# Macaron layer stack: the first mixture's rows added beside attention, past keys placed by ScalarE, another order in the entry loop

## Chip, cores and metric

The kernel runs on one core of one Trainium2 chip, as one launch. The metric is device time in microseconds (us), the median over runs; lower is better.

## The reference, cut to what matters

`x` holds 16 entries of 256 rows with 128 features (4096 rows). Six sublayers are added to it in turn:

```python
x = x + 0.5 * ffn(layernorm(x), k0, k1, k2, s0, s1, s2)
x = x + linear_attention(layernorm(x), ...)
x = x + 0.5 * ffn(layernorm(x), k0, k1, k2, s0, s1, s2)
x = x + 0.5 * mixture(layernorm(x), ...)     # first mixture: 8 experts, 2 per row
x = x + recurrent_attention(layernorm(x), ...)
x = x + 0.5 * mixture(layernorm(x), ...)     # second mixture

def recurrent_attention(h, past, ...):       # 16 heads of 8 features, entries of 256 rows
    output = lin(merge(softmax(q @ k.T * SCALE) @ v), Wo, bo)
    rq, rk, rv = lin(output, Wrq, brq), lin(past, Wrk, brk), lin(past, Wrv, brv)
    rctx = merge(softmax(rq @ rk.T * SCALE) @ rv).mean(over the 2 past states)
    gate = sigmoid(lin(concat([output, rctx]), Wg, bg))
    return output * (1 - gate) + rctx * gate

def mixture(xf, ...):
    topw, sel = top_k(xf @ Wr + br, 2)
    topw = softmax(topw)
    return sum over the 2 chosen experts of topw * (gelu(xf @ W1[e] + b1[e]) @ W2[e] + b2[e])
```

## The kernel before

`x` stays in SBUF as 32 tiles of 128 rows; four tiles are a chunk (8 chunks), two tiles an entry (16 entries). The parts follow each other: the front (both dense layers and linear attention), the first mixture (`moe_*` with `moe_a`), attention (`att_*`), the second mixture (`moe_*` with `moe_b`) and the output.

**The end of a mixture.** Expert results are scattered into the DRAM tensor `mixed`. When all are there, `moe_sync` reads them back chunk by chunk into `b.yl`, which has room for two chunks, so that chunk c waits until chunk c-2 is added. `moe_vector` adds each chunk to `x` with eight `scalar_tensor_tensor` (L871) and, in the first mixture, takes `bn_stats` of its four tiles (L880). Then `stats_vector` and `stats_scalar` make mean and 1/sd of all 32 tiles at once (L58 to L76, L84), and `normalise` (L89) makes the input `b.xn` of the first entry.

**Attention** is a software pipeline over entries. The events of a step are a list that all engines walk: `unit` (scores of two heads, TensorE L1232, exponential on ScalarE L1359), `max` (score columns for the row maximum, TensorE L1207, VectorE L1533), `turn` (L1213, L1354), `pv` (L1247), `save` (L1340), `flip` (L1254; L1560 to L1570), and the projections of the next entry: `norm` (L89), `prep x`, `prep k`, `prep q` (L1272), whose results are split by ScalarE and VectorE (L1347, L1552), drafted to DRAM and staged back by SyncE (L1409, L1413), and placed per head group by GpSimd (`place`, L1497, L1500). `mid out` (L1290, L1385) and `mid rq` make the query for the past states, `fin` the gate and the mix, `route` the routing of finished entries for the second mixture. Each engine takes its events in the order of the list. `max`, `flip` and the projections share three PSUM banks (`s_free`), `unit`, `turn` and some others two pairs of banks (`st_free`).

`run_prologue` prepares entry 0 and the past keys and values. `run_steps` then makes three opening steps (here step 0: own and prep; step 1: own, mid and prep; step 2: own, mid, rec and prep), 12 turns of a hardware loop, and four closing steps. The loop's body has its own order: `FULL_AT` and `ONCE_AT` give each event a position, 100 for each unit. The other steps are made by rules in `step_order`.

The past keys are masked per head into `k_rec` (in `wide`): VectorE does it in the prologue with 16 `tensor_scalar` of 96x512 (L1541), and at the end of step 0 it writes the 32 selector rows with one copy of 32x8192 (L1546). ScalarE writes the selector rows of `k_own` ahead of the prologue (L1389).

Of the kernel before, what the change touches and what calls it, by code (L numbers as in the profile page):

```python
# [23 lines left out]
P = 128  # L24
# [3 lines left out]
CT = 4  # L28
# [22 lines left out]
def stats_vector(v, nc, b, s, layer):  # L51

    done = s["stats"]
    n = 0
    mean, diff, var, sd, r, t = (b.ln[:, k, :] for k in range(6))
    even, odd = b.bn[:, :, 0:3], b.bn[:, :, 3:6]
    v.wait_ge(b.bn_done, TILES * (layer + 1))
    nc.vector.tensor_tensor(mean, even[:, :, 1], odd[:, :, 1], ALU.add).then_inc(done, 1)  # L58
    nc.vector.tensor_tensor(diff, even[:, :, 1], odd[:, :, 1], ALU.subtract).then_inc(done, 1)
    nc.vector.tensor_tensor(var, even[:, :, 2], odd[:, :, 2], ALU.add).then_inc(done, 1)  # L60
    v.wait_ge(done, 3)
    nc.vector.tensor_scalar(mean, mean, 0.5, None, ALU.mult).then_inc(done, 1)
    nc.vector.tensor_tensor(diff, diff, diff, ALU.mult).then_inc(done, 1)
    nc.vector.tensor_scalar(var, var, 1.0 / C, LN_EPS, ALU.mult, ALU.add).then_inc(done, 1)
    v.wait_ge(done, 6)
    nc.vector.scalar_tensor_tensor(var, diff, 0.25, var, ALU.mult, ALU.add).then_inc(s["var"], 1)
    v.wait_ge(s["sd"], 1)
    nc.vector.reciprocal(r, sd).then_inc(done, 1)
    v.wait_ge(done, 7)
    nc.vector.tensor_tensor(t, r, r, ALU.mult).then_inc(done, 1)  # L70
    v.wait_ge(done, 8)
    nc.vector.tensor_tensor(t, t, var, ALU.mult).then_inc(done, 1)
    v.wait_ge(done, 9)
    nc.vector.tensor_scalar(t, t, -0.5, 1.5, ALU.mult, ALU.add).then_inc(done, 1)
    v.wait_ge(done, 10)
    nc.vector.tensor_tensor(r, r, t, ALU.mult).then_inc(done, 1)  # L76
    v.wait_ge(done, 11)


def stats_scalar(act, nc, b, s, layer):  # L80

    nc.scalar.activation(b.warm[0:1, layer:layer + 1], b.ident[0:1, 0:1], ACT.Sqrt)
    act.wait_ge(s["var"], 1)
    nc.scalar.activation(b.ln[:, 3, :], b.ln[:, 2, :], ACT.Sqrt).then_inc(s["sd"], 1)  # L84


def normalise(nc, b, out, tile):

    return nc.vector.tensor_scalar(out, b.x[:, tile, :], b.ln[:, 0, tile], b.ln[:, 4, tile],  # L89
                                   ALU.subtract, ALU.mult)  # L90


STATS_SEMS = ["stats", "var", "sd"]
# [8 lines left out]
            "row_index", "bt_full", "bt_ready", "z_full", "z_gelu", "h_used", "y_out", "sent_0", "sent_1", "sent_2", "sent_3", "back_0", "back_1", "mixed",  # L102
# [8 lines left out]
DEPTH = 4  # L111
RING = 4
# [9 lines left out]
              "sent_2": 320, "sent_3": 288, "back_0": 8 * NCH, "back_1": 8 * NCH, "mixed": CT * NCH, "x_added": NCH,  # L122
# [517 lines left out]
def moe_sync(sp, nc, b, s):  # L640
# [114 lines left out]
def moe_vector(v, nc, b, s, stats):  # L755
# [1216 lines left out]
```

## Time and profile before

| | us |
|---|---|
| runs | 1644.17, 1646.55, 1646.8 (median 1646.55) |
| the profiled execution, its own time | 1649.55 |
| the span of its profile | 1647.7 |
| busy in the span: TensorE / VectorE / ScalarE / GpSimd | 1403.1 / 1040.0 / 890.7 / 592.1 |
| mean granted TensorE clock | 0.932 of full speed |

The span runs from the first to the last instruction of one execution; its own time holds 1.85 us more around it. Busy shares are means over stages with different limits, so a change in one stage is read from the rows of that stage.

### The profile page before, as it was taken

Reading aid. Unit: us, or ns where it says so; the run is one execution under the profiler, and the core shown is the slowest. Engines: PE = TensorE matmul, PEld = TensorE weight load, DVE = VectorE, ACT = ScalarE, POOL = GpSimd, SP = SyncE. Lnnn points to the kernel's source line nnn. Section 1 sums busy time; section 2 is a strip of 40 time slices with the busy share of each in tenths; the row PEclk is TensorE's granted clock in tenths of the full one; section 3 lists DMA queues with packets and bytes.
Section 4 is the critical chain, followed back from the end, with each engine's and each line's share of the span. In section 5 each row is a group of like instructions: output and inputs, shape, how many; then the busy total and the mean of one; then the engine's idle time right before and its main releaser. Section 6 shows DMA issues by size and latency. Waiting matters only on the chain.

```text
span 1647.7 us, 33493 instructions
## 1 busy us (share of the span) xinstructions
PE 1403.1 (85%) x9970; PEld 1065.8 (65%) x9970; DVE 1040.0 (63%) x2961; ACT 890.7 (54%) x1551; POOL 592.1 (36%) x1101
## 2 busy tenths in 40 slices
PE   5999999299953679999999999999999998659990
PEld 4788777299952346666666666666666665459990
DVE  4666688422235547778887888887888877532224
ACT  4656656155532336666666666666666656425550
POOL 2443155545532222224422342424332422225551
PEclk9999999599985779999999999999999999879995
DMA  8500001277743111110111011110111000047765
GB/s 283 229 1 1 1 27 39 73 221 227 228 134 115 33 49 49 49 46 16 54 48 54 22 38 48 54 45 16 53 49 54 23 8 24 7 143 222 227 206 155
DMA packets 94846, 138.79 MB, mean 84 GB/s; under 512 B 13956, under 2 KB 71820, under 8 KB 92707
## 3 DMA queue, kind: packets, MB, share of 16 engines
q1 hardware_dynamic: 84050, 120.27, 23.4%
q0 software_dynamic: 9088, 16.88, 2.9%
q8 instruction: 45, 0.74, 0.2%
q10 hardware_dynamic: 1616, 0.53, 0.1%
q14 instruction: 47, 0.38, 0.1%
HBM read 88.66 MB, written 50.79 MB: 85 GB/s over the span
## 4 chain that ended last, share of the span: by engine, by line
PE 70%; DVE 12%; issue 5%; DMA 5%; ACT 3%; POOL 2%; SPq 1%; DVEq 1%; ACTq 0%; POOLq 0%
PE banks L1207 11%; PE banks L1247 10%; PE banks L1232 9%; PE banks L706 8%; PE banks L716 8%; PE banks L271 3%; PE banks L272 3%; DVE m_rec L1533 2%; PE banks L1254 2%; PE banks L1213 2%; DVE m_own L1533 2%; DVE x L871 2%; DMA shared<-mixed 2%; PE banks L1272 1%; POOL sorted L494 1%
## 5 line engine op out<-in xcount | busy, mean ns | idle before, releaser
L1359 ACT ACTIVATE work<-banks 128x1024 f32<-128x1024 f32 x384 | 383.7, 1025 | 131.9 <-PE banks L1232 130.4
L1533 DVE TENSOR_REDUCE m_rec<-banks 128x2 fp32r<-128x512 f32 x512 | 334.8, 684 | 65.7 <-PE banks L1207 65.3
L1500 POOL TENSOR_SCALAR parts<-shared,headmask 96x256 fp32r<-96x256 f32 x256 | 117.6, 474 | 367.0 <-DMA shared<-draft_k 259.0
L745 ACT ACTIVATE work<-banks,work 128x256 f32<-128x256 f32 x312 | 148.0, 474 | 183.2 <-PE banks L706 183.1
L1207 PE MATMUL banks<-wide,q_rec 96*128 96x512 f32 x512 | 226.7, 455 | 5.4 <-DVE m_rec L1533 5.0
L676 POOL DMA_INDIRECT mixed<-shared,row_index x156 | 153.3, 983 | 167.1 <-DVE shared L846 135.1
L716 PEld LDWEIGHTS banks<-work 128*128 128x128 f32 x1248 | 187.2, 191 | 15.7
L1533 DVE TENSOR_REDUCE m_own<-banks 128x2 fp32r<-128x512 f32 x256 | 167.0, 685 | 39.3 <-PE banks L1207 39.2
L1232 PE MATMUL banks<-q_rec,wide 128*128 128x256 f32 x1024 | 180.5, 299 | 10.4 <-ACT w_raw L1385 5.1
L706 PE MATMUL banks<-xn,work 128*128 128x256 f32 x624 | 188.4, 387 | 0.0
L716 PE MATMUL banks<-work 128*128 128x128 f32 x1248 | 188.2, 274 | 0.0
L1232 PEld LDWEIGHTS banks<-q_rec,wide 128*128 128x128 f32 x1024 | 149.0, 192 | 28.6 <-ACT w_raw L1385 8.9
L833 DVE COPY xn<-banks 128x256 f32<-128x256 f32 x78 | 33.1, 425 | 208.9 <-PE banks L697 208.9
L1207 PE MATMUL banks<-parts,q_own 96*128 96x512 f32 x256 | 118.0, 480 | 38.3 <-DVE m_own L1533 24.4
L1247 PE MATMUL banks<-work,v_rec 128*32 128x256 f32 x2048 | 138.9, 388 | 1.6 <-ACT pvs L1340 1.6
L1207 PEld LDWEIGHTS banks<-wide,q_rec 96*128 96x128 f32 x512 | 96.6, 190 | 66.2 <-DVE m_rec L1533 44.5
L505 DVE SCALAR_TENSOR_TENSOR parts<-banks,parts 128x512 fp32r<-128x512 f32 x128 | 84.1, 687 | 69.9 <-ACT parts L354 69.8
L1461 POOL DMA_INDIRECT sorted<-xb,slot x64 | 64.0, 999 | 171.8 <-DVE slot L1648 157.1
L271 PE MATMUL banks<-parts,k 128*128 128x512 f32 x256 | 107.4, 420 | 0.6 <-DVE parts L505 0.6
L354 ACT ACTIVATE parts<-banks 128x512 fp32r<-128x512 f32 x128 | 71.3, 594 | 63.2 <-PE banks L272 59.9
L272 PE MATMUL banks<-parts,k 128*128 128x512 f32 x256 | 100.6, 393 | 0.0
L706 PEld LDWEIGHTS banks<-xn,work 128*128 128x128 f32 x624 | 97.8, 196 | 1.3
(290 smaller groups left out, 2385.8 us busy)
## 6 DMA issues: line engine op xcount, KB each, us to landing
work<-in_experts SPq DMA_DIRECT2D x78, 578.0 KB, 4.0
sorted<-shared SPq DMA_DIRECT2D x16, 1032.0 KB, 16.9
xb<-sorted SPq DMA_DIRECT2D x78, 129.0 KB
shared<-mixed SPq DMA_DIRECT2D x16, 512.0 KB, 3.9
shared<-draft_k SPq DMA_DIRECT2D x48, 128.0 KB, 2.6
shared<-draft_q SPq DMA_DIRECT2D x48, 128.0 KB, 2.6
shared<-draft_rq SPq DMA_DIRECT2D x48, 128.0 KB, 2.6
draft_k<-splits SPq DMA_DIRECT2D x16, 256.0 KB, 2.0
```

Of the source, the lines that this page charges most:

```text
L271: pe.matmul(bank[:, e, :], w, b.h_hi[:, k, :], start=k == 0, stop=False)
L272: mm = pe.matmul(bank[:, e, :], w, b.h_lo[:, k, :], start=False, stop=k == HB - 1)
L676: nc.gpsimd.indirect_dma_start(b.mixed[:, :], bass.IndirectOffsetOnAxis(ap=b.row_index[:, n % DEPTH, h:h + 1], axis=0), b.yrow[:, n % DEPT ...
L706: pe.matmul(bank[:, m, 0:SLOTS], b.wb[:, n % DEPTH, P * m:P * m + P], b.bt[:, n % 2, :], start=True, stop=True).then_inc(s["z_full"], 1)
L716: mm = pe.matmul(bank[:, BLK_Y[n % 2], P * half:P * half + P], b.h[:, n % 2, k, P * half:P * half + P], b.wb[:, n % DEPTH, 512 + P * k:512 ...
L745: nc.scalar.activation(b.h[:, n % 2, m, :], bank[:, m, 0:SLOTS], ACT.Gelu, bias=b.wb[:, n % DEPTH, 1024 + m:1025 + m]).then_inc(s["z_gelu" ...
L1207: pe.matmul(out_s, lhs, rhs, start=True, stop=True).then_inc(s["s_full"], 1)
L1232: mm = pe.matmul(bank[:, st + n // 2, SEQ * (n % 2):SEQ * (n % 2) + SEQ], lhs, rhs, start=True, stop=True)
L1247: mm = pe.matmul(bank[32 * j:32 * j + 32, PV_BANK, 0:SEQ], val, b.p[:, first + j // 2, at:at + SEQ], start=t == 0, stop=t == BT - 1)
L1359: nc.scalar.activation(b.p[:, k.slot("unit", P_SLOTS), :].rearrange("p (a n) -> p a n", a=2), bank[:, st:st + 2, :], ACT.Exp, scale=SCALE) ...
L1500: ins = nc.gpsimd.tensor_scalar(b.k_own[0:QK, 4 * g + h, :], b.k_parts[:, g, 0:SEQ], b.headmask[0:QK, h:h + 1], 1.0, ALU.mult, ALU.mult)
L1533: nc.vector.reduce_max(cols[:, t, at:at + 2 * step:step], src.rearrange("p (a n) -> p a n", a=2), AX.X).then_inc(s["s_free"], 1)
```

## The change

1. **Rows of the first mixture.** `b.yl` now lies in `wide` and holds all eight chunks. In the first mixture SyncE reads back three chunks, then goes on to attention, and reads the other five after the first entry's `q` is staged (event `back`). The adding is a function `combine`, called by events `comb`: chunk 0 first of all in the prologue, chunks 1 and 2 later in it, chunks 3 to 6 in step 0, chunk 7 in step 1. In the second mixture all eight reads are issued one behind the other, and the adding is as before.
2. **Statistics.** `stats_vector` and `stats_scalar` are gone. After each chunk VectorE makes `bn_stats` and `bn_aggr`, and GpSimd makes shift and scale for four tiles with eight small instructions (event `stat`). `normalise` becomes multiply, add.
3. **Past keys.** They are projected first in the prologue, staged into `k1`'s room, and placed by ScalarE in step 1 in four events (`place past`): each a copy of 32x2048 selector rows and four activations of 96x512 with a scale from `headmask`. They wait until all chunks are added, since `wide` holds the chunks until then.
4. **The loop's order**: other numbers in `FULL_AT` and `ONCE_AT`.

```diff
 (moe_sync)
-    for c in range(NCH):
-        if c > 1:
-            sp.wait_ge(*s.at("x_added", c - 1))
-        sp.dma_start(b.yl[:, c % 2, :, :], back[c]).then_inc(s[f"back_{c % 2}"], 16)
+    for c in range(NCH if s.turn == 1 else FIRST_BACK):
+        sp.dma_start(b.yl[:, c, :, :], back[c]).then_inc(s[f"back_{c}"], 16)
...
 (ONCE_AT, two of its 21 lines; of FULL_AT's 8 lines all change)
-    ("norm", "x", 0): 10,
+    ("norm", "x", 0): 255,
-    ("mid", "rq", 0): 335,
+    ("mid", "rq", 0): 198,
...
 (step_order)
+    if own and not mid:
+        for g in range(NG):
+            side[g, 1] += [("comb", "x", 3 + g, 0, 0), ("stat", "x", 3 + g, 0, 0)]
+    elif own and not rec:
+        side[0, 0] += [("comb", "x", 3 + NG, 0, 0), ("stat", "x", 3 + NG, 0, 0)]
+        for g, at in enumerate(((1, 1), (2, 0), (2, 1), (3, 0))):
+            side[at] += [("place", "past", g, 0, 0)]
...
 (run_prologue)
-    events = [("prep", kind, 0, 0, 0) for kind in ("x", "k", "q")]
-    events += [("past", "k", 0, 0, 0), ("prep", "v", 0, 0, 0), ("past", "v", 0, 0, 0)]
+    events = [("comb", "x", 0, 0, 0), ("stat", "x", 0, 0, 0), ("norm", "first", 0, 0, 0), ("past", "k", 0, 0, 0)]
+    events += [("prep", kind, 0, 0, 0) for kind in ("x", "k", "q")]
+    events += [("back", "x", c, 0, 0) for c in range(FIRST_BACK, NCH)]
+    events += [("comb", "x", 1, 0, 0), ("prep", "v", 0, 0, 0), ("past", "v", 0, 0, 0)]
+    events += [("comb", "x", 2, 0, 0)]
+    events += [("stat", "x", c, 0, 0) for c in (1, 2)]
     events += [("place", kind, g, 0, 0) for g in range(NG) for kind in ("k", "q")]
     events += maxima("next", 0) + [("turn", "next", 0, 0, 0)]
-    events += [("place", "past", g, 0, 0) for g in range(NG)]
...
 (att_scalar)
+    def place_past(g):
+        heads = slice(4 * g, 4 * g + 4)
+        if g == 0:
+            act.wait_ge(s["staged_past"], STAGE_DMAS * 16)
+            act.wait_ge(moe["x_added"], NCH)
+        nc.scalar.copy(b.k_rec[QK:P, heads, :].rearrange("p h (a n) -> p (h a) n", a=PAST),
+                       b.sel[QK:P, NH + 4 * PAST * g:NH + 4 * PAST * (g + 1), None].to_broadcast([32, 4 * PAST, SEQ])
+                       ).then_inc(s["sel_rec"], 1)
+        for h in range(4):
+            ins = nc.scalar.activation(b.k_rec[0:QK, 4 * g + h, :], b.past_parts[:, g, :], ACT.Copy,
+                                       scale=b.headmask[0:QK, h:h + 1])
+        ins.then_inc(s["placed_past"], 1)
...
 (att_vector)
+        elif what == "comb":
+            combine(v, nc, b, moe, g)
+            v.wait_ge(*moe.at("x_added", g + 1))
+            for j in range(CT):
+                nc.vector.bn_stats(b.bn[:, g * CT + j, :], b.x[:, g * CT + j, :]).then_inc(s["a_bn"], 1)
+            v.wait_ge(s["a_bn"], CT * g + CT)
+            for j in range(CT):
+                nc.vector.bn_aggr(b.mv[:, g * CT + j, :], b.bn[:, g * CT + j, :]).then_inc(s["a_mv"], 1)
```

VectorE between the first mixture and the first score columns: before, the end of the adding, eight times the pair L871 and L880 in all, then the statistics (L58 to L76), the normalising (L89) and the splits of k, q and past (L1552).

```order
537 L871 SCALAR_TENSOR_TENSOR x<-shared,rt,x 128x128 x8
538 L880 BN_STATS bn<-x 128x6 x4
539 L58 TENSOR_TENSOR ln<-bn 128x32
...
550 L76 TENSOR_TENSOR ln<-ln 128x32
551 L1513 MEMSET running 128x8
552 L1516 TENSOR_SCALAR bg<-bg 128x1
553 L89 TENSOR_SCALAR xn<-x,ln 128x128 x2
554 L1552 SCALAR_TENSOR_TENSOR splits<-banks,bk,splits 128x256
555 L1552 SCALAR_TENSOR_TENSOR splits<-banks,bq,splits 128x256
556 L1552 SCALAR_TENSOR_TENSOR splits<-banks,brk,splits 128x512
557 L1533 TENSOR_REDUCE m_own<-banks 128x2 x4
558 L1541 TENSOR_SCALAR wide<-work,headmask 96x512 x16
```

The same place of the changed kernel (its L836 is the adding, L53 the normalising, L1558 the splits, L1536 the maxima):

```order
525 L836 SCALAR_TENSOR_TENSOR x<-wide,rt,x 128x128 x8
526 L1542 BN_STATS bn<-x 128x6 x4
527 L1545 BN_AGGR mv<-bn 128x2 x4
528 L53 TENSOR_SCALAR xn<-x,ln 128x128 x2
529 L1558 SCALAR_TENSOR_TENSOR splits<-banks,brk,splits 128x512
530 L1558 SCALAR_TENSOR_TENSOR splits<-banks,bk,splits 128x256
531 L1558 SCALAR_TENSOR_TENSOR splits<-banks,bq,splits 128x256
532 L836 SCALAR_TENSOR_TENSOR x<-wide,rt,x 128x128 x8
533 L1542 BN_STATS bn<-x 128x6 x4
534 L1545 BN_AGGR mv<-bn 128x2 x4
```

One chunk instead of eight stands ahead of the first normalising, the past split ahead of k and q, and the 16 placings are gone from VectorE.

ScalarE in step 1, from the split of q on: before, the save and the exponentials (L1359) follow.

```order
290 L1347 ACTIVATE splits<-banks,bq 128x256
291 L1340 COPY pvs<-banks 128x256
292 L1359 ACTIVATE work<-banks 128x1024 x2
293 L1354 CAST q_own<-banks 32x256
294 L1340 COPY pvs<-banks 128x256
```

The changed kernel there (L1338 is the exponential, L1304 the selector rows, L1308 the masked past keys):

```order
287 L1328 ACTIVATE splits<-banks,bq 128x256
288 L1304 CAST wide<-sel 32x2048
289 L1308 ACTIVATE wide<-k,headmask 96x512 x4
290 L1321 COPY pvs<-banks 128x256
291 L1338 ACTIVATE work<-banks 128x1024
292 L1304 CAST wide<-sel 32x2048
293 L1308 ACTIVATE wide<-k,headmask 96x512 x4
294 L1338 ACTIVATE work<-banks 128x1024
295 L1335 CAST q_own<-banks 32x256
296 L1304 CAST wide<-sel 32x2048
297 L1308 ACTIVATE wide<-k,headmask 96x512 x4
```

Four such blocks of five instructions now stand between the split of q and the last exponential of the step.

VectorE at the head of the loop's body: before, the normalising (L89) comes first, ahead of the flip (L1560 to L1570), the maxima and the gate (L1578 to L1584).

```order
645 L89 TENSOR_SCALAR xn<-x,ln 128x128
...
647 L89 TENSOR_SCALAR xn<-x,ln 128x128
...
649 L1533 TENSOR_REDUCE m_own<-banks 128x2
...
651 L1560 RECIPROCAL inv<-banks 128x8
...
659 L1533 TENSOR_REDUCE m_own<-banks 128x2 x2
...
667 L1584 SCALAR_TENSOR_TENSOR y<-y,kept 128x256
```

The changed kernel there (L1558 is the split of rq, L1590 the gate's last instruction):

```order
637 L1566 RECIPROCAL inv<-banks 128x8
...
643 L1536 TENSOR_REDUCE m_own<-banks 128x2
...
647 L1536 TENSOR_REDUCE m_own<-banks 128x2
...
649 L1558 SCALAR_TENSOR_TENSOR splits<-banks,brq,splits 128x256
...
657 L1590 SCALAR_TENSOR_TENSOR y<-y,kept 128x256
...
659 L53 TENSOR_SCALAR xn<-x,ln 128x128
```

The flip comes first, the split of rq comes ahead of the gate, and the normalising behind it.

## Rows read from the trace of the kernel before

**Rows 1.** Stages: us, busy of each engine, clock, DMA share, GB/s.
```profile
572.40:614.10 41.70, 29.91 (x154) 17.67 (x155) 23.06 (x39) 14.27 (x24) 10.46 (x25) 0.80 0.15 48
720.06:1357.59 637.53, 600.50 (x4906) 412.09 (x4906) 519.84 (x1299) 413.83 (x655) 215.41 (x472) 0.99 0.12 40
```

**Rows 2.** Timeline, end of the first mixture: start, us, engine, what, [idle before, releaser].
```profile
485.37 2.31 DVE L871 SCALAR_TENSOR_TENSOR x<-shared,rt,x 128x128 f32<-128x128 f32 x8 [9.21 <-DMA shared<-mixed]
...
509.84 0.87 DVE L880 BATCH_NORM_STATS2 bn<-x 128x6 f32<-128x128 f32 x4
...
512.20 3.60 ACT L1389 CAST parts<-sel 32x4096 fp32r<-32x4096 f32 x1
...
513.91 0.59 DVE L89 TENSOR_SCALAR xn<-x,ln 128x128 f32<-128x128 f32 x2
```

**Rows 3.** VectorE's aggregate by source line; GpSimd's timeline of one chunk's statistics in the front.
```profile
L1596 DVE BATCH_NORM_AGGREGATE mv<-bn x32: 181/182/185, 679.8 to 1437.1; 128x2 f32<-128x6 f32 x32
...
12.77 0.24 POOL L440 TENSOR_SCALAR ln<-mv 128x4 f32<-128x4 f32 x1 [11.87 <-DVE mv L525]
...
15.66 0.20 POOL L453 TENSOR_TENSOR ln<-ln 128x4 f32<-128x4 f32 x1
```

**Rows 4.** Timeline of the prologue.
```profile
518.63 0.33 SPq L1409 DMA_DIRECT2D draft_k<-splits  x1
...
525.91 0.43 SPq L1409 DMA_DIRECT2D draft_past<-splits  x1
...
528.86 2.34 PE L1207 MATMUL banks<-parts,q_own 96*128 96x512 f32 x4 [5.05 <-POOL q_own L1497]
...
529.27 1.25 SPq L1413 DMA_DIRECT2D work<-draft_past  x3
```

**Rows 5.** Timeline of steps 0 and 1, VectorE and the context's transpose.
```profile
535.09 6.42 DVE L1541 TENSOR_SCALAR wide<-work,headmask 96x512 fp32r<-96x512 f32 x16 [2.94 <-DMA work<-draft_past]
...
547.07 2.49 DVE L1533 TENSOR_REDUCE m_own<-banks 128x2 fp32r<-128x512 f32 x4 [2.66 <-PE banks L1207]
...
562.93 2.49 DVE L1533 TENSOR_REDUCE m_own<-banks 128x2 fp32r<-128x512 f32 x4 [4.52 <-PE banks L1207]
...
572.33 4.42 DVE L1546 CAST wide<-sel 32x8192 fp32r<-32x8192 f32 x1
572.45 0.41 PE L1286 MATMUL banks<-ident,w_raw 128*128 128x128 f32 x2 [0.65 <-DVE w_raw L1566]
...
583.36 0.48 DVE L1552 SCALAR_TENSOR_TENSOR splits<-banks,brq,splits 128x256 fp32r<-128x256 f32 x1 [3.45 <-ACT splits L1347]
```

**Rows 6.** Timeline of ScalarE, prologue and step 1.
```profile
520.12 0.69 ACT L1347 ACTIVATE splits<-banks,brk 128x512 fp32r<-128x512 f32 x1 [1.23 <-PE banks L1258]
...
588.84 0.47 ACT L1347 ACTIVATE splits<-banks,bq 128x256 fp32r<-128x256 f32 x1 [0.75 <-PE banks L1272]
...
600.88 1.02 ACT L1359 ACTIVATE work<-banks 128x1024 f32<-128x1024 f32 x1 [5.20 <-PE banks L1232]
```

**Rows 7.** Normalising by source line (ns min/median/max), then timeline at one turn's head.
```profile
L89 DVE TENSOR_SCALAR xn<-x,ln x32: 331/344/1690, 513.9 to 1252.4; 128x128 f32 x24, 128x128 f32<-128x128 f32 x8
...
1036.86 1.83 POOL L1500 TENSOR_SCALAR parts<-shared,headmask 96x256 fp32r<-96x256 f32 x4
1037.80 1.65 DVE L89 TENSOR_SCALAR xn<-x,ln 128x128 f32 x2 [0.47 <-issue]
1040.10 0.50 PE L1207 MATMUL banks<-parts,q_own 96*128 96x512 f32 x1 [1.12 <-DVE m_own L1533]
1041.68 0.74 PE L1232 MATMUL banks<-q_rec,wide 128*128 128x256 f32 x4 [0.42 <-ACT w_raw L1385]
```

**Rows 8.** Chain that ended last, and VectorE's timeline, at the end.
```profile
1615.17 4.43 DMA shared<-mixed
...
1624.27 4.42 DMA shared<-mixed
...
1641.32 2.32 DVE L871 SCALAR_TENSOR_TENSOR x<-shared,rt,x 128x128 f32<-128x128 f32 x8 [0.70 <-DMA shared<-mixed]
```

More of the change, by code:

```diff
@@ L47 @@
     pass
[L51 to L84, printed above, removed]
 def normalise(nc, b, out, tile):
-    return nc.vector.tensor_scalar(out, b.x[:, tile, :], b.ln[:, 0, tile], b.ln[:, 4, tile],
-                                   ALU.subtract, ALU.mult)
-STATS_SEMS = ["stats", "var", "sd"]
+    return nc.vector.tensor_scalar(out, b.x[:, tile, :], b.ln[:, 4, tile], b.ln[:, 0, tile],
+                                   ALU.mult, ALU.add)
 MOE_SEMS = ["xn_ready", "picked", "hot", "counted",
@@ L121 @@
               "z_full": HB * NBLK, "z_gelu": HB * NBLK, "h_used": HB * NBLK, "y_out": NBLK, "sent_0": 320, "sent_1": 320,
-              "sent_2": 320, "sent_3": 288, "back_0": 8 * NCH, "back_1": 8 * NCH, "mixed": CT * NCH, "x_added": NCH,
+              "sent_2": 320, "sent_3": 288, **{f"back_{c}": 16 for c in range(NCH)}, "mixed": CT * NCH, "x_added": NCH,
               "rt": 4, "rt_diff": NCH, "rt_exp": 1}
@@ L913 @@
-    "flip": (105, 525, 780, 1025, 1125, 1380, 1625, 1725, 1980, 2225, 2325, 2425),
-    "place": (940, 1540, 2150, 2460)}
-ONCE_AT = {
-    ("norm", "x", 0): 10,
-    ("mid", "out", 0): 120,
-    ("fin", "ctx", 0): 125,
-    ("prep", "x", 0): 335,
-    ("fin", "gate", 0): 210,
-    ("mid", "rq", 0): 335,
+    "own_max": ((81, 110, 127, 162), (756, 820, 835, 862), (1225, 1368, 1390, 1417), (1831, 1920, 1990, 2062)),
+    "rec_max": ((273, 320, 378, 443, 468, 527, 530, 605), (905, 927, 928, 1048, 1105, 1120, 1123, 1225), (1493, 1520, 1533, 1631, 1686, 1701, 1711, 1798), (2105, 2120, 2128, 2243, 2305, 2320, 2330, 2335)),
@@ new lines @@
+    "own_turn": (311, 923, 1523, 2123),
+    "rec_turn": (718, 1343, 1930, 2360),
+    "save": (335, 542, 745, 950, 1139, 1316, 1642, 1794, 1940, 2153, 2327, 2363),
+    "pv": (310, 522, 722, 922, 1122, 1310, 1510, 1722, 1903, 2117, 2322, 2355),
+    "flip": (13, 582, 780, 945, 1237, 1368, 1570, 1830, 1968, 2127, 2352, 2438),
+    "place": (651, 1515, 2223, 2380)}
+ONCE_AT = {
+    ("norm", "x", 0): 255,
+    ("mid", "out", 0): 138,
+    ("fin", "ctx", 0): 173,
+    ("prep", "x", 0): 395,
+    ("fin", "gate", 0): 242,
+    ("mid", "rq", 0): 198,
@@ L922 @@
     ("fin", "mix", 0): 610,
     ("prep", "k", 0): 615,
-    ("prep", "q", 0): 740,
-    ("fin", "mix", 1): 1135,
-    ("route", "stat", 0): 1140,
-    ("keep", "out", 0): 1145,
-    ("route", "turn", 0): 1735,
-    ("route", "logits", 0): 1810,
-    ("route", "pick", 0): 1815,
-    ("route", "mark", 0): 1820,
-    ("route", "rank", 0): 2085,
-    ("route", "send", 0): 2090,
-    ("own", "ctx", 0): 2352,
-    ("prep", "v", 0): 2350,
-    ("route", "sent", 0): 2352}
+    ("prep", "q", 0): 648,
+    ("fin", "mix", 1): 1197,
@@ L939, in full_order @@
+    ("route", "stat", 0): 1268,
+    ("keep", "out", 0): 1355,
+    ("route", "turn", 0): 1565,
+    ("route", "logits", 0): 1702,
+    ("route", "pick", 0): 1720,
+    ("route", "mark", 0): 1769,
+    ("route", "rank", 0): 1917,
+    ("route", "send", 0): 1977,
+    ("own", "ctx", 0): 2359,
+    ("prep", "v", 0): 2331,
+    ("route", "sent", 0): 2396}
 def full_order():
@@ L1103, in count_event @@
             k.add("summed", int(kind == "rec" and u == 1))
-    elif what in ("keep", "norm", "place"):
+    elif what in ("keep", "norm", "place", "comb", "stat", "back"):
         pass
@@ L1325, in att_tensor, with att_scalar @@
     run_steps(pe, k, body)
-def att_scalar(act, nc, b, s, layer):
+def att_scalar(act, nc, b, s, moe):
     bank = b.banks
-    stats_scalar(act, nc, b, s, layer)
     act.sem_inc(s["st_free"], ST_SLOTS)
     k = Counts()
+    def place_past(g):
[10 more added lines that the diff above has]
+        ins.then_inc(s["placed_past"], 1)
     def body(what, kind, g, u, t, e):
-        if what in ("max", "pv", "flip", "keep", "norm", "place", "route"):
+        if what == "place" and kind == "past":
+            place_past(g)
+            return
+        if what in ("max", "pv", "flip", "keep", "norm", "place", "route", "comb", "stat", "back"):
             return
```

116 lines of the change are left out of this document (62 added, 54 removed).

## The prediction

> **What bounds the kernel now.** I read the stage table first. In the loop TensorE is busy 600.5 of 637.5 us, and the stretch is twelve turns of 53.1 us [rows 1]: what a turn can win is about the 3 us that TensorE idles in it. In step 1 TensorE is busy 29.9 of 41.7 us at a clock of 0.80 [rows 1]: there chains of transfers and single waits decide, and whatever leaves such a chain is won whole. Next I read the timeline where the first mixture ends: VectorE adds chunk after chunk from 485.37 and attention's first instruction starts at 513.91 [rows 2], with TensorE idle throughout. Then come the prologue and the two opening steps event by event [rows 4, 5, 6], one head of a turn [rows 7] and the end [rows 8].
>
> **The change part by part.**
>
> *Ahead of the first normalising.* Before: 28.5 us, from 485.37 to 513.91 [rows 2]. After: one adding of 2.31, its bn_stats to about 3.1 us [rows 2], four aggregates of 0.18 with one wait, 0.7, then eight instructions on GpSimd, which took 15.86 - 12.77 = 3.1 us in the front [rows 3]: 7.0 us with a semaphore hop. Gain 21.5. The 3.60 us copy on ScalarE, which held the first xT copy to 515.8 [rows 2], can now run earlier, since ScalarE no longer waits for the variance: gain 0.4.
>
> *The rest of the prologue.* The past split now stands ahead of k on VectorE and SyncE. Before, k's draft was issued 4.7 us after the normalising began (518.63 - 513.91). The past draft took 3.4 us to its staging (525.91 to 529.27), and the staging landed about 4.5 us behind its last issue, 530.5 to 535.1 [rows 4, 5]. So k's draft leaves 1.5 us later and its data stand in line behind 768 KB of staging, some 2.7 us more. Chunks 1 and 2 (3.8 us each on VectorE: 3.1 and 0.7) and their statistics end about 16 us behind the normalising, when GpSimd could first place k's group anyway. The first score columns came 15.0 us after the normalising (528.86 - 513.91 [rows 2, 4]); I put them at 19. Loss 4.2; bounds 1.5 (issue alone) and 7 (staging and GpSimd's queue both in full).
>
> *Step 0.* VectorE's 16 placings ran 6.42 us behind a wait of 2.94, ahead of maxima that TensorE waited for [rows 5]: gain 6.3. Four chunks of 3.8 us come in. Chunk 3 stands ahead of the maxima at 547.07, where VectorE idled 2.66: 1.1 lost. Chunk 4 stands behind the split of q, chunk 5 ahead of the maxima at 562.93, in an idle of 4.52 and the chain of transfers that ends there: 0.5 together. Chunk 6 stands between the flips, where only some 2 us are idle, and delays the context's transpose at 572.45 by 1.7. Net gain 3.0; bounds 6 (all four hidden) and a loss of 5 (if they are stretched by GpSimd's placing, below).
>
> *Step 1.* The selector copy of 4.42 us at 572.33 goes from VectorE, which it held to 576.75; the context's transpose was at 572.45 [rows 5], and the next scores and maxima can follow it by about 2 us, so the maxima gain 2.0 of the 2.3 between. Chunk 7 fits in the 3.45 us that VectorE idled ahead of the split of rq [rows 5]. ScalarE takes over the placing behind the split of q (588.84 + 0.47 = 589.3). A block is a 32x2048 copy, half of the 3.60, and four activations of 96x512 with a scale from memory. The nearest row with such an operand and 512 columns took 0.69 [rows 6], about 0.6 where they overlap: 1.8 + 4 x 0.6 = 4.2, four blocks 16.8. Between them stand two exponentials of 1.02 and three short copies of 0.4, 3.2. The last exponential, and the first maxima over past keys, start at 589.3 + 16.8 + 3.2 = 609.3 instead of 600.88 [rows 6]. ScalarE's idle there (5.20 in that row alone) is used up first and is in this sum. Loss 8.4; bounds 6 (blocks of 3.7) and 10 (no overlap, 4.6).
>
> The row of 0.69 is longer than the copy of equal width. The Trainium skill, ScalarE: Activation LUTs, section "What ACT_TABLE_LOAD costs", says why: 186 ns and 0.833 ns a column with immediate operands, some 93 ns more for each operand read per partition, and an overlap of 93 ns back to back. By it an estimate of one placing is 0.71, 0.61 in a row, and the sum stays where the row puts it.
>
> *The end.* Before, reading back waited for the adding, so that the eight chunks took from 1615.17 to 1643.64, with 4.43 for the first and further transfers of 4.42 in the chain [rows 8]. With all reads issued at once only the first is waited for: 4.43 + 8 x 2.32 = 23.0 instead of 28.5. Gain 5.4; bounds 6 and 2 (if the reads share bandwidth so that chunks land slower than 2.3 us apart).
>
> *The loop.* At the head of a turn the normalising of two tiles stands first on VectorE: 0.47 of issue and 1.65 us. Alone the two took 0.59; the row by line has a median of 344 ns and a longest of 1690 [rows 2, 7]. It runs while GpSimd places the last group (1036.86 to 1038.7). TensorE then idles 1.12 for a maximum, and 0.42 for mid out [rows 7]. In the new order the flip and maxima come first and the normalising behind the gate, where GpSimd is done (route's rank and send also come a good unit earlier, so that placing ends earlier). The 1.12 goes, of the 0.42 half; against it the gate on TensorE and prep x come close behind what they wait for, about 0.5. The rest is permuted with the same counts: 24 units, 48 maxima, 12 pv. I see no reason for either sign there and take 0. Gain 1.0 a turn, 12.0 in all; bounds 2.5 (most of the idle) and a loss of 0.5.
>
> For the normalising: the Trainium skill, SBUF — State Buffer, section "Who interferes with whom", says VectorE and GpSimd share one pair of ports under an exclusive lock, and that VectorE takes it in 2-port modes and, for reads, with two SBUF inputs. The first agrees with 1.65 against 0.59. The second speaks against this change: the adding has two SBUF inputs; see the last rival.
>
> **The sum.** -21.5 - 0.4 + 4.2 - 3.0 - 2.0 + 8.4 - 5.4 - 12.0 = -31.7. The profiled execution took 1649.55 (span 1647.7), so I expect 1617.9 for one like it. The median of the runs shown lies 3.0 lower, at 1646.55: 1614.9, that is 1615.
>
> **The rivals.**
> - *The new order is worth nothing* (within 0.4 a turn). For it: TensorE is busy 94% and a stall removed in one place may come back at the next wait. Against: the 1.12 has one plain cause. Time 1646.6 - 19.7 = 1627. Chance 0.2.
> - *More is won*: 1.8 us or more a turn, or ScalarE's blocks cost half since part of them runs under waits. Time about 1600. Chance 0.15.
> - *The adding is slowed by GpSimd* in step 0. If each of the 24 adding instructions of chunks 4 to 6 waits as one normalising did ((1.65 - 0.59) / 2 = 0.5 us), VectorE loses up to 12 us there; perhaps half shows, since GpSimd idles for staged data most of the step. Time 1621 with the loop's gain. Chance 0.1. This is what that rule of the SBUF page would do here.
> - *Not faster: VectorE's gate blocks the banks.* In the new body VectorE waits for the gate's tanh, does three gate instructions and then the normalising ahead of any maximum of group 1. If the tanh is late by an exponential (1.02) and the normalising still meets GpSimd (2.1), VectorE frees no bank for some 5 us while TensorE has 3 free banks and about 3 us of other work. Price near 2 us a turn at the worst place, and the same again if prep x waits behind it. It decides from a net loss of 1.6 us a turn (19.7 / 12): 1646 and more. Against: placing by GpSimd is done by then. Chance 0.06.
>
> My forecast as summed, 1606 to 1622, has 0.49. The range is 1601 to 1632, reaching to the first three rivals and leaving out the ends, 2 in 10. A measurement here tells 0.2%, 3.3 us, from no change. Faster by more than that 0.92, within it 0.03, slower 0.05.
>
> **What would show it.** In the changed profile: the first normalising 7 us after the first adding starts; first maxima about 19 us behind it; no VectorE block over wide; in step 1 ScalarE busy without a gap from the split of q to the last exponential, nearly 20 us; turns of 52.1 us, with the normalising at 0.6 and no 1 us idle ahead of the third maximum; at the end eight additions without a wait. I am wrong if turns do not shorten, if the adding instructions grow beyond 0.3 us, or if prep x or the first maxima over past keys wait much longer than summed.

## The result, and the profile after

| | before | after |
|---|---|---|
| median of the runs taken together, us | 1645.92 | 1600.82 |
| lowest and highest of 4 runs each | 1644.17, 1646.8 | 1594.93, 1603.44 |
| ratio, 95% interval | | 0.9733, 0.9714 to 0.9752 |
| span of the profile | 1647.7 | 1597.7 |
| VectorE / ScalarE busy | 1040.0 / 890.7 | 1010.0 / 911.3 |

The kernel is 2.7% faster, some 45 us, where 31.7 were summed. The forecast was 1615; the median lies 0.2 us below the lower end of the range (1601), less than its own runs differ by, in the case called *more is won*. The two spans differ by 50.0 us, 5 more than the medians, since the profiled execution before was 3.6 us above its median and the one after 1.4 below. I split the spans at the same events in both traces; a step ends where TensorE starts to transpose its context (L1286 before, L1252 after). Each row is the after length minus the before length.

| stretch | forecast | measured |
|---|---|---|
| start to first adding | 0 | -1.1 |
| first adding to first normalising | -21.5 | -21.7 |
| from there to first score columns | -0.4 + 4.2 | +3.3 |
| from there to the end of step 0 | -3.0 | +1.8 |
| step 1 | -2.0 + 8.4 | +9.3 |
| step 2 | 0 | -1.6 |
| 12 turns and their seams | -12.0 | -32.2 |
| closing steps and second mixture | 0 | -0.4 |
| last adding | -5.4 | -7.4 |
| sum | -31.7 | -50.0 |

The timeline of the changed kernel where attention starts; it answers [rows 2, 4].

```profile
484.26 2.31 DVE L836 SCALAR_TENSOR_TENSOR x<-wide,rt,x 128x128 f32<-128x128 f32 x8 [9.01 <-DMA wide<-mixed]
...
491.11 0.60 DVE L53 TENSOR_SCALAR xn<-x,ln 128x128 f32<-128x128 f32 x2 [3.21 <-POOL ln L1470]
...
505.30 1.25 SPq L1396 DMA_DIRECT2D shared<-draft_q  x3
...
506.34 1.85 POOL L1506 TENSOR_SCALAR parts<-shared,headmask 96x256 fp32r<-96x256 f32 x4
...
508.86 0.39 POOL L1503 CAST q_own<-shared 96x256 fp32r<-96x256 f32 x1 [0.67 <-DMA shared<-draft_q]
...
509.40 2.34 PE L1173 MATMUL banks<-parts,q_own 96*128 96x512 f32 x4 [7.94 <-POOL q_own L1503]
```

The first normalising starts 6.85 us after the first adding (7.0 forecast), and the first score columns 18.3 us behind it (19 forecast).

The table by stretch: step 1 and the loop with two closing steps; it answers [rows 1] (us, busy PE, PEld, DVE, ACT, POOL, clock, DMA share, GB/s).

```profile
554.70:606.20 51.50, 33.82 (x156) 19.10 (x156) 22.43 (x55) 31.73 (x45) 17.14 (x44) 0.70 0.12 39
707.56:1315.30 607.74, 594.59 (x4907) 410.11 (x4907) 502.55 (x1302) 418.99 (x656) 215.24 (x472) 1.00 0.13 42
```

The loop stretch took 607.74 for 637.53 before, with the same work (4907 matmuls for 4906). TensorE now idles 13.2 us in it for 37.0, and it is 5.9 us less busy for the same count, at a clock of 1.00 for 0.99. In step 1 the clock is 0.70 for 0.80.

Normalising by source line and, from the timeline, a head of a turn; they answer [rows 7].

```profile
L53 DVE TENSOR_SCALAR xn<-x,ln x32: 337/341/347, 491.1 to 1217.3; 128x128 f32 x24, 128x128 f32<-128x128 f32 x8
...
806.57 0.39 POOL L1503 CAST q_rec<-shared 96x256 fp32r<-96x256 f32 x1
806.60 0.74 PE L1198 MATMUL banks<-q_own,parts 128*128 128x256 f32 x4 [0.52 <-ACT q_rec L1335]
...
808.10 0.22 DVE L1576 TENSOR_TENSOR w_raw<-w_raw,rec_tmp 128x64 f32<-128x64 f32 x1
808.25 2.48 DVE L1536 TENSOR_REDUCE m_own<-banks 128x2 fp32r<-128x512 f32 x4
...
813.39 0.60 DVE L53 TENSOR_SCALAR xn<-x,ln 128x128 f32 x2
```

GpSimd's last placing of the turn ends at 806.96, ahead of the addition of L1576 and of the maxima. No normalising takes over 347 ns; the longest was 1690. The four maxima follow without a wait.

Step 0 and step 1, timeline of VectorE, of ScalarE and, in one row, of TensorE; they answer [rows 5, 6].

```profile
529.94 2.44 DVE L836 SCALAR_TENSOR_TENSOR x<-wide,rt,x 128x128 f32<-128x128 f32 x8
532.41 0.87 DVE L1542 BATCH_NORM_STATS2 bn<-x 128x6 f32<-128x128 f32 x4
533.32 0.38 DVE L1545 BATCH_NORM_AGGREGATE mv<-bn 128x2 f32<-128x6 f32 x4
533.62 2.45 DVE L1536 TENSOR_REDUCE m_own<-banks 128x2 fp32r<-128x512 f32 x4
534.33 0.80 PE L1173 MATMUL banks<-parts,q_own 96*128 96x512 f32 x1 [3.76 <-DVE m_own L1536]
...
539.78 3.08 DVE L836 SCALAR_TENSOR_TENSOR x<-wide,rt,x 128x128 f32<-128x128 f32 x8
...
571.59 1.89 ACT L1304 CAST wide<-sel 32x2048 fp32r<-32x2048 f32 x1
573.51 2.56 ACT L1308 ACTIVATE wide<-k,headmask 96x512 fp32r<-96x512 f32 x4
...
593.26 1.00 ACT L1338 ACTIVATE work<-banks 128x1024 f32<-128x1024 f32 x1
```

Chunk 4 of the adding stands directly ahead of four maxima, with no wait between them, and TensorE waits 3.76 us for the first of these maxima. The last exponential of step 1 starts 21.7 us behind the first block of past keys, with ScalarE busy all the way (20.0 forecast).

The end, timeline of VectorE; it answers [rows 8].

```profile
1577.06 17.89 DVE L836 SCALAR_TENSOR_TENSOR x<-wide,rt,x 128x128 f32<-128x128 f32 x64 [9.22 <-DMA wide<-mixed]
```

The eight additions are one run of 17.89 us, where they had taken 24.0 us between waits.

### The profile page after: what moved, and what is told of

Read it like the earlier page. It is cut to its first block, busy times and chain, and to the rows that moved or that the text cites. A ratio compares the mean times of both kernels' runs of the same rounds, so it can differ in the third digit from the quotient of the medians.

```text
span 1597.7 us, 33564 instructions
## 1 busy us (share of the span) xinstructions
PE 1404.4 (88%) x9970; PEld 1066.3 (67%) x9970; DVE 1010.0 (63%) x2964; ACT 911.3 (57%) x1568; POOL 613.5 (38%) x1165
## 4 chain that ended last, share of the span: by engine, by line
PE 78%; DVE 8%; ACT 4%; issue 3%; POOL 3%; DMA 3%; SPq 1%; ACTq 0%; POOLq 0%; DVEq 0%
PE banks L1173 12%; PE banks L1213 12%; PE banks L1198 11%; PE banks L666 9%; PE banks L676 8%; PE banks L233 3%; PE banks L234 3%; PE banks L1220 3%; DVE m_rec L1536 2%; PE banks L1179 2%; DVE x L836 2%; PE banks L1238 2%; ACT work L1338 2%; POOL sorted L456 1%; PE banks L657 1%
## 5 line engine op out<-in xcount | busy, mean ns | idle before, releaser
L1338 ACT ACTIVATE work<-banks 128x1024 f32<-128x1024 f32 x384 | 383.3, 1024 | 128.2 <-PE banks L1198 124.5
L1536 DVE TENSOR_REDUCE m_rec<-banks 128x2 fp32r<-128x512 f32 x512 | 331.9, 683 | 65.3 <-PE banks L1173 63.8
L1173 PE MATMUL banks<-wide,q_rec 96*128 96x512 f32 x512 | 216.7, 454 | 8.7 <-ACT wide L1308 6.9
L1536 DVE TENSOR_REDUCE m_own<-banks 128x2 fp32r<-128x512 f32 x256 | 164.2, 684 | 28.3 <-PE banks L1173 28.2
L1198 PE MATMUL banks<-q_rec,wide 128*128 128x256 f32 x1024 | 176.7, 295 | 5.3 <-ACT q_rec L1335 3.0
L1173 PEld LDWEIGHTS banks<-wide,q_rec 96*128 96x128 f32 x512 | 92.7, 190 | 65.9 <-DVE m_rec L1536 36.9
L1173 PE MATMUL banks<-parts,q_own 96*128 96x512 f32 x256 | 109.7, 472 | 16.7 <-DVE m_own L1536 8.6
L1198 PE MATMUL banks<-q_own,parts 128*128 128x256 f32 x512 | 95.4, 311 | 11.5 <-ACT q_rec L1335 6.3
```

Of the source, the lines that this page charges most:

```text
L1173: pe.matmul(out_s, lhs, rhs, start=True, stop=True).then_inc(s["s_full"], 1)
L1198: mm = pe.matmul(bank[:, st + n // 2, SEQ * (n % 2):SEQ * (n % 2) + SEQ], lhs, rhs, start=True, stop=True)
L1338: nc.scalar.activation(b.p[:, k.slot("unit", P_SLOTS), :].rearrange("p (a n) -> p a n", a=2), bank[:, st:st + 2, :], ACT.Exp, scale=SCALE) ...
L1536: nc.vector.reduce_max(cols[:, t, at:at + 2 * step:step], src.rearrange("p (a n) -> p a n", a=2), AX.X).then_inc(s["s_free"], 1)
```

## The experiments

A turn below is the distance between two starts of mid out in one profile, as a mean over the same eleven intervals: 53.34 before, 50.48 after. Each ratio is against the kernel before, measured beside it on the same chip. The length of an opening step, counted as in the table above, is less sure than that of a turn: with the same instructions in it, step 1 took 40.0 to 42.2 us in the profiles of the kernel before and its five variants, and 50.4 to 52.6 in those of the changed kernel and three of its variants.

**First question: what of the gain is the loop's order, what the normalising's place, what the end?** Theory: the normalising beside GpSimd's placing. Four kernels.

The kernel before with the normalising alone moved:

```diff
-    ("norm", "x", 0): 10,
+    ("norm", "x", 0): 255,
```

> The kernel before with one number changed: the normalising in the loop's body stands at 255 instead of 10, behind the gate. Theory 1 (the loop's gain is the normalising, which no longer meets GpSimd's placing and no longer stands ahead of the maxima): turns of 53.3 us fall to about 51, the two normalisings take 0.7 instead of 1.65 to 1.94, ratio about 0.985. Theory 2 (the gain is spread over the whole table): turns fall by no more than 1.1 us, ratio 0.992 to 1.0. If GpSimd is the cause of the length, the normalising is short in either case.

Measured: 1626.28, ratio 0.9886 (0.9849 to 0.9924), turns 51.42, the longest normalising 346 ns. One number gives 19 us, and two thirds of what a turn gains. This edit takes away the overlap and changes the place at once; the second question parts them.

The kernel before with all of the new `FULL_AT` and `ONCE_AT`, and the changed kernel with the old ones (the same edit the other way):

> The kernel before with both tables of the loop's order taken from the changed kernel, and nothing else. If the order alone makes the loop's gain: turns of 50.5 us as in the changed kernel, 32 us less in all, ratio 0.980 to 0.982. If it needs the other parts (statistics on other buffers, past keys placed elsewhere): less, above 0.985.

Measured: 1615.06, ratio 0.981 (0.9775 to 0.9845), turns 50.47.

> The changed kernel with the old tables of the loop's order. If the parts add up: turns of 53.3 us, 32 us slower than the changed kernel, ratio to the kernel before 0.990 to 0.993 (8.9 us won ahead of the loop and 7 at the end). The forecast on record had these parts at 19.7 us, ratio 0.988.

Measured: 1632.81, ratio 0.9916 (0.9885 to 0.9947), turns 52.95. The two parts of the change add up within their intervals: 0.0190 for the order and 0.0084 for the rest make 0.0274, beside 0.0267 for the whole. So the order is worth some 31 us, and the adding, the statistics and the past keys together 14.

The kernel before with room for eight chunks and all reads issued at once:

```diff
-        if c > 1:
-            sp.wait_ge(*s.at("x_added", c - 1))
-        sp.dma_start(b.yl[:, c % 2, :, :], back[c]).then_inc(s[f"back_{c % 2}"], 16)
+        sp.dma_start(b.yl[:, c, :, :], back[c]).then_inc(s[f"back_{c}"], 16)
```

> The kernel before with room for eight chunks and all reads of mixed issued one behind the other, in both mixtures; the adding and the statistics as before. Theory: only the end gains, 6 to 7 us (the adding runs without a wait, 24.0 to about 18 us, and the output's transfers start earlier), ratio 0.996. The first mixture gains nothing or 0.2 us, as VectorE hardly waited there. Rival: transfers share bandwidth so that the first chunk lands later, and the gain is under 4 us.

Measured: 1637.08, ratio 0.9953 (0.9933 to 0.9972). The last adding is one run of 17.89 us here too. Behind the first, each chunk was there before VectorE had added the one ahead of it.

**Second question: does the place of the normalising count, or the overlap? And what do the opening steps cost?** Four kernels.

The changed kernel with the normalising back at 10:

```diff
-    ("norm", "x", 0): 255,
+    ("norm", "x", 0): 10,
```

> The changed kernel with the normalising put back to the head of the loop's body (10 instead of 255), the rest of the new tables kept. There routing's rank and send come earlier, so GpSimd's placing should be over when the turn begins. Theory 1 (the overlap with GpSimd is what cost): the normalising takes 0.7 also here and turns stay within 0.5 us of 50.5, within 6 us of the changed kernel. Rival (its place ahead of the maxima is what cost): turns rise by 1 us or more, 12 us or more in all, though it is short. If GpSimd is still placing at the head, it takes 1.65 or more and the run decides nothing between the two.

Measured: 1601.07, ratio 0.974 (0.9722 to 0.9758), turns 50.45. From its timeline, the head of a turn:

```profile
757.21 1.83 POOL L1506 TENSOR_SCALAR parts<-shared,headmask 96x256 fp32r<-96x256 f32 x4
759.00 0.39 POOL L1503 CAST q_own<-shared 96x256 fp32r<-96x256 f32 x1
759.34 0.39 POOL L1503 CAST q_rec<-shared 96x256 fp32r<-96x256 f32 x1
759.82 0.62 DVE L53 TENSOR_SCALAR xn<-x,ln 128x128 f32 x2 [0.48 <-issue]
```

The placing is over at 759.73, and the normalising first in the turn takes 0.62 and costs nothing. It was the overlap, and not the place.

The changed kernel with the same past-key blocks in the same places, but on VectorE:

```diff
-            ins = nc.scalar.activation(b.k_rec[0:QK, 4 * g + h, :], b.past_parts[:, g, :], ACT.Copy, scale=b.headmask[0:QK, h:h + 1])
+            ins = nc.vector.tensor_scalar(b.k_rec[0:QK, 4 * g + h, :], b.past_parts[:, g, :], b.headmask[0:QK, h:h + 1], None, ALU.mult)
```

> The changed kernel with the same four blocks of past keys in step 1 placed by VectorE instead of ScalarE (copy of 32x2048, four multiplications of 96x512 each). VectorE idles 3.3, 6.0, 3.2 and 7.7 us in step 1, and its 16 multiplications and selector copy took 6.4 and 4.4 us before. Theory: ScalarE's 18 us chain is gone and the gap from step 1's mid out to step 2's falls from 48.3 to 40 to 43 us, ratio to the changed kernel 0.995. Rival: VectorE's blocks meet GpSimd's placing and stand ahead of maxima, and 3 us or less are won.

Measured: 1599.12, ratio 0.9723 (0.9704 to 0.9743), where the kernel with the normalising at 10, measured beside it, took 1601.07. Step 1 takes 50.4 us, within the scatter of the 50.4 to 52.6 with ScalarE, and the distance from step 1's mid out to step 2's is 49.2 us and not 40 to 43. So some 2 us may be won and not 8; the rival held. VectorE's timeline in this kernel shows why:

```profile
573.09 1.22 DVE L1535 CAST wide<-sel 32x2048 fp32r<-32x2048 f32 x1
574.35 1.67 DVE L1539 TENSOR_SCALAR wide<-k,headmask 96x512 fp32r<-96x512 f32 x4
575.94 2.48 DVE L1520 TENSOR_REDUCE m_own<-banks 128x2 fp32r<-128x512 f32 x4
```

The block is 2.9 us for ScalarE's 4.45 (the three behind it, beside GpSimd, 3.4 to 3.8), but it stands ahead of maxima that TensorE waits for: 3.06 us until the first of them.

The changed kernel with chunks 3 to 6 a unit earlier in the list, which puts them behind the maxima instead of ahead of them:

```diff
-            side[g, 1] += [("comb", "x", 3 + g, 0, 0), ("stat", "x", 3 + g, 0, 0)]
+            side[g, 0] += [("comb", "x", 3 + g, 0, 0), ("stat", "x", 3 + g, 0, 0)]
```

> The changed kernel with chunks 3 to 6 of step 0 added right behind the maxima of their group, where VectorE then idled 3.3 us for the flip, instead of behind the turn of the same group. Theory (a chunk ahead of maxima is in the chain, since TensorE's next unit waits for these maxima; a chunk behind them is beside the unit, the exponential and the save): step 0 gets 4 to 6 us shorter. Rival (VectorE's work in step 0 is a sum that must be done anyway): within 2 us.

Measured: 1592.79, ratio 0.9693 (0.9672 to 0.9713). Step 0 ends 62.7 us behind the first adding, for 70.9. Both are counted to the end of the transposes. So the chunks were not covered where they stood.

Both edits together:

> Both of the last two edits in the changed kernel. If they add up: 10 us or more below the changed kernel, about 1590.

Measured: 1591.02, ratio 0.9676 (0.9654 to 0.9697). This is the fastest kernel of the study, 10 us under the changed one. Step 1 takes 48.8 us, where each edit alone left it at 50.4 and 51.1. The difference between the two best kernels is within their intervals.

**Third question: what is the other third of the loop's gain, and the 3.3 us of the prologue?** Four kernels.

The kernel before with six positions of the routing moved (the first and the last shown):

```diff
-    ("route", "turn", 0): 1735,
+    ("route", "turn", 0): 1565,
...
-    ("route", "send", 0): 2090,
+    ("route", "send", 0): 1977,
```

> The kernel before, with only the six positions of the routing (turn 1735 to 1565, logits, pick, mark, rank, send 2090 to 1977) moved to the new ones; the normalising keeps its place 10, and all of attention's rows theirs. The new tables together give 2.9 us a turn in the kernel before (1615), and the normalising's place alone gave 1.9 (1626). Theory 1, the routing's short steps stand in the chain that ends a turn, and earlier they are out of it: about 1 us a turn, 1632. Rival, they are hidden where they stand and the rest of the gain is in the order of the attention's own rows: within 3 us of before, 1644.

Measured: 1640.17, ratio 0.9964 (0.9946 to 0.9982), turns 52.72. The normalising is short again (at most 349 ns), though its place is the old one, since GpSimd's last placing is now over 0.5 us or more before it starts. But turns are of three lengths, 51.3 (four), 52.7 (three) and 54.2 (four). The timeline of a long one says what took the normalising's place:

```profile
762.90 2.09 DVE L1570 TENSOR_TENSOR w_raw<-w_raw,rec_tmp 128x64 f32<-128x64 f32 x1
763.05 1.84 POOL L1500 TENSOR_SCALAR parts<-shared,headmask 96x256 fp32r<-96x256 f32 x4
764.91 1.27 DVE L1533 TENSOR_REDUCE m_rec<-banks 128x2 fp32r<-128x512 f32 x2
...
765.57 1.83 POOL L1500 TENSOR_SCALAR parts<-shared,headmask 96x256 fp32r<-96x256 f32 x4
766.11 0.19 DVE L1560 RECIPROCAL inv<-banks 128x8 f32<-128x8 f32 x1
```

And its table by stretch, a long turn, a short one, and 3 us before and after 767 in the long one:

```profile
718.90:773.20 54.30, 51.59 (x412) 34.88 (x412) 44.10 (x110) 35.06 (x56) 18.68 (x41) 0.97 0.13 41
827.20:878.60 51.40, 49.81 (x412) 34.28 (x412) 42.45 (x111) 34.78 (x56) 18.66 (x41) 1.00 0.14 43
764.00:767.00 3.00, 1.58 (x9) 0.99 (x8) 2.97 (x6) 0.11 (x1) 3.00 (x8) 1.00 0.00 0
767.00:770.00 3.00, 3.00 (x23) 1.40 (x22) 0.75 (x2) 0.85 (x2) 1.08 (x3) 0.50 0.00 0
```

An addition of 0.22 us takes 2.09 beside the placing. TensorE, waiting for the maximum behind it, is busy 1.58 of 3 us, and in the next 3 us its granted clock is 0.50 (1.2 GHz). The turn without either is 2.9 us shorter. The turns of 52.7 have the long addition (2.08) without the lower clock. So the collision costs 1.4 us a turn and the clock, which fell behind four of the seven collisions, 1.5 more.

The complement, all of the new tables but the routing's six numbers:

> The kernel before with all new tables but the routing's six positions. Theory 1 (the routing's order carries about 1 us a turn): 1626, turns of 51.4. Rival (it carries nothing, the attention's rows carry it): 1615, turns of 50.5.

Measured: 1622.19, ratio 0.9863 (0.9842 to 0.9884), turns 51.25. Here the normalising is away from the placing, but in its timeline the addition again is not:

```profile
763.93 1.83 POOL L1500 TENSOR_SCALAR parts<-shared,headmask 96x256 fp32r<-96x256 f32 x4
...
765.25 1.27 DVE L1570 TENSOR_TENSOR w_raw<-w_raw,rec_tmp 128x64 f32<-128x64 f32 x1
765.72 0.39 POOL L1497 CAST q_own<-shared 96x256 fp32r<-96x256 f32 x1
766.05 0.39 POOL L1497 CAST q_rec<-shared 96x256 fp32r<-96x256 f32 x1
```

It takes 1.27 (0.89 to 1.28 over the turns), 1.05 more than alone, and turns are 0.8 longer than with all tables. The time is near the 1626 of the first theory, but its reason falls: the routing's steps were in nobody's way. They stand on GpSimd ahead of the last two placings, and so decide which of VectorE's instructions these meet. In the old order the turns without a collision take 51.4 us, whether the normalising (51.42, the first kernel) or the placing was moved (51.3, the short turns). In the new order a turn takes 51.25 with the collision and 50.47 without. What the order gives beyond, TensorE's share of eleven turns shows, first with the normalising alone moved:

```profile
663.60:1229.20 565.60, 548.08 (x4511) 375.50 (x4511) 467.28 (x1200) 382.82 (x606) 205.08 (x451) 1.00 0.14 44
```

And with all new tables in the kernel before:

```profile
664.90:1220.10 555.20, 545.55 (x4511) 377.35 (x4511) 462.37 (x1200) 385.86 (x606) 204.53 (x451) 1.00 0.14 44
```

TensorE idles 17.5 us in the first and 9.7 in the second, 0.7 us a turn less for the same 4511 matmuls.

The changed kernel with the past keys' projection behind the first k and q:

```diff
-    events = [..., ("norm", "first", 0, 0, 0), ("past", "k", 0, 0, 0)]
+    events = [..., ("norm", "first", 0, 0, 0)]
     events += [("prep", kind, 0, 0, 0) for kind in ("x", "k", "q")]
+    events += [("past", "k", 0, 0, 0)]
```

> The changed kernel, with the past keys' projection in the prologue behind the first step's k and q in place of ahead of them. First normalising to first maxima took 14.95 us before and 18.29 after; if the past keys' rows ahead of k are the cause, this is again near 15 and the kernel 2 to 3 us faster (1598). Rival: the past keys' transfers and their placing are then late for the recent blocks, or the 3 us are VectorE's second chunk and not the order: first maxima within 1 us of after's place, total 1601 or above.

Measured: 1601.14, ratio 0.9748 (0.9725 to 0.9772); first score columns 19.8 us behind the first normalising, later than after. The expected gain was not there, nor did the past keys' staging take it. Its timeline shows the next thing in line:

```profile
500.48 1.25 SPq L1397 DMA_DIRECT2D shared<-draft_q  x3
...
504.62 0.24 POOL L1458 TENSOR_SCALAR ln<-mv 128x4 f32<-128x4 f32 x1 [0.24 <-DVE mv L1546]
...
507.48 0.20 POOL L1471 TENSOR_TENSOR ln<-ln 128x4 f32<-128x4 f32 x1
507.65 1.84 POOL L1507 TENSOR_SCALAR parts<-shared,headmask 96x256 fp32r<-96x256 f32 x4
```

q's transfers are issued 10.3 us behind the first normalising, for 14.2 in the changed kernel (505.30), but GpSimd places nothing before it has made the statistics of chunks 1 and 2, until 507.68.

The same edit on the fastest kernel:

> The version with chunks 3 to 6 behind the maxima and past keys placed by VectorE (1591), with the past keys' projection behind the first k and q as well. If that gives its 2 to 3 us here too: 1588. Rival: VectorE, which then copies the past keys in step 0, is late with something else: 1591 or above.

Measured: 1593.81, ratio 0.9682 (0.9656 to 0.9709): no gain either. Moving these statistics behind the placing as well was not tried.

## Why the prediction was right in its direction and wrong in its size

**Ahead of the first normalising, right.** 21.7 for 21.5, with each part as worked out.

**The rest of the prologue, right in size, in part by another limit.** +3.3 for +3.8. The prediction had k's data late by the past keys' transfers, and GpSimd placing k's group at about 16 us. GpSimd did start on k 15.2 us behind the first normalising (506.34), straight after its statistics; but what the first score columns waited for was q's data, 0.67 us after that group. With q's transfers out of the way it is GpSimd's statistics alone, and no earlier. Both limits were named, for k; that they nearly coincide was not seen.

**Step 0, wrong: "Net gain 3.0" was a loss of 1.8.** (Against the five variants of the kernel before, and with two of the changed kernel, all with the same instructions in the step, it is 1.4 to 2.8.) The step that failed is that VectorE's idle ahead of maxima can cover a chunk. In that idle TensorE waits for a chain that goes back through VectorE itself. A chunk of 3.7 us standing ahead of four maxima (529.94 to 533.62 above) delays that chain by nearly its length. Behind the maxima the same chunks cost 8.2 us less in the profile, and the whole kernel took 1592.79 for 1600.82; their intervals against the kernel before do not overlap. The rival of the slowed adding came true in part: one chunk took 3.08 for 2.31, another 2.44, about 1 us together and not 12. The sign of 0.3 us for an adding instruction was set too low to tell anything: their median is 0.35 in both kernels, and the longest 0.35 before and 0.56 after.

**Step 1, +9.3 for +6.4.** A block was 4.45 us for 4.2, so that the four took 1.0 more. The 1.8 us won at mid out by the missing selector copy was gone by the split of q, which came 16.4 and 16.3 us into the step. And TensorE was 3.5 us busier for the same 154 matmuls (33.4 for 29.9; the row above reaches into the next step by two), at a clock of 0.70 for 0.80. How much of these 3.5 us lies in the chain stays open, and part of the 9.3 is the scatter of this step. What the prediction did not ask is whether ScalarE was the reason for the loss: with VectorE in its place step 1 is as long, within that scatter.

**The end, right, too small.** 7.4 for 5.4. The adding itself gave 6.1 (24.0 to 17.89, since no chunk after the first is waited for), and the writing of the output behind it 1.3 more (4.1 us to 2.7), which the sum had left out.

**The loop, the mis-sized term: 12 forecast, 32.2 measured.** The prediction named the right collision and priced it by the two waits of TensorE in one head of a turn, 1.12 and half of 0.42. Less the 0.5 that it set against them this is 0.8 a turn, and not the 1.0 that it took. The head was also one of the two mildest of eleven: the pair of normalisings took 1.65 there and 1.89 to 1.94 in the nine others. Three things were missing.

1. The collision cost TensorE more than those two waits. Removing it alone gave 1.92 a turn and not 1.0: of these 1.60 are idle time (35.1 us in the eleven turns before, 17.5 with the normalising moved) and 0.32 busy time.

```profile
667.00:1253.70 586.70, 551.63 (x4512) 379.54 (x4512) 481.77 (x1200) 382.21 (x606) 205.24 (x451) 0.99 0.13 42
```

2. Now and then TensorE's clock fell behind it. In three of the eleven turns before (54.2 us for 53.0) the table by stretch shows a fall like this one, and with the normalising moved in none:

```profile
717.00:720.00 3.00, 1.59 (x11) 1.23 (x10) 2.79 (x5) 1.94 (x2) 1.73 (x5) 1.00 0.00 0
720.00:723.00 3.00, 2.58 (x12) 2.05 (x12) 1.71 (x5) 1.34 (x3) 0.00 (x0) 0.77 0.00 0
723.00:726.00 3.00, 3.00 (x21) 2.28 (x23) 1.70 (x5) 1.65 (x3) 0.00 (x0) 0.67 0.00 0
```

That is 1.15 us in such a turn, 0.3 over all, and part of the 1.92. The eight other collisions before came without the fall; why it followed three of them stays open. In the changed kernel no turn is over 50.62.

3. "The rest is permuted with the same counts", priced at 0, held 0.95 a turn. Of this 0.7 is idle time of TensorE, in waits of 0.2 to 0.3 each that the working of one head of a turn did not list. It is only to be had with the routing moved: with attention's rows and the normalising in the new order and the routing in the old, the addition of L1570 meets the placing instead, and turns stay at 51.25. The prediction noted that the placing ends earlier, but gave it no price, since it looked only at the one instruction that was long in the trace before.

The two together, 1.92 + 0.95 = 2.87, are the 2.86 measured. Which of attention's rows hold the 0.95 stays open; no kernel moved them singly.

The stretch of [rows 1] called "twelve turns of 53.1" was also not that: it runs over ten turns and into the closing steps. The number 12 by which the gain was multiplied was right.

**The total.** The loop and the end gave 22 us more than summed, the prologue, step 2 and the rest some 4 more, and the first two steps took back 7.7. That the result is still at the edge of the range is in part luck. *More is won* came true by its first condition, a turn's gain of 2.86 for its 1.8, and not by its second, cheaper blocks on ScalarE.

The Trainium skill, SBUF — State Buffer, section "Who interferes with whom", says that a VectorE instruction with two SBUF inputs contends with a GpSimd instruction that reads SBUF, and one that reads at most one outside the 2-port modes does not. The traces agree: the addition with two SBUF inputs grew from 0.22 to 2.09, while the maxima, which read banks, stayed at 1.27 for two beside the same placing. The prediction turned that rule only on the adding of the first mixture, where it was worth 1 us. In the loop it is worth 0.8 us a turn (51.25 to 50.47), on an instruction of 0.22.

## What to carry to other kernels

Where one VectorE instruction is long beside GpSimd, list every VectorE instruction in that stretch that reads SBUF, and ask which of them GpSimd's run will meet in the new order; what must move is the overlap, and moving GpSimd's work is as good as moving VectorE's. Before work is put into an engine's idle time, follow the wait that ends that idle: if it leads back to the same engine, put the work behind the instruction that others wait for. A stall of TensorE may cost more than its length: read the granted clock of the microseconds behind it. And read more than one turn before pricing a wait.

## What the runs showed of the hardware

- An addition on VectorE that met a run of GpSimd instructions waited out the run, not one of them: 2.09 us for the one that started 0.15 us ahead of four multiplications (1.84 together) and ended 0.10 behind them, and 2.08 to 2.10 in all seven turns of that kernel where they met.
- Of eight reads of 512 KB issued together none behind the first was waited for: 64 additions in 17.89 us, 2.24 a chunk, in two kernels.
- ScalarE's four scaled copies of 96x512 took 2.56 us, 0.64 each, and the copy of 32x2048 1.89. VectorE took 1.67 for the four and 1.22 for the copy, and up to 2.45 beside GpSimd.
